# A mixture of experts whose first rows come from the finished table of tokens, and whose weights are split in place

**Profile.** The page is one execution under the profiler, slowest core; times in us unless marked ns, Lnnn a source line. Parts: engine busy times, 40 slices in busy tenths (PEclk is TensorE's granted clock), DMA queues, the critical chain, the costliest instruction groups (busy, mean ns, idle before and its releaser), DMA issues. The chain is left out here.

```text
span 914.2 us, 11718 instructions
## 1 busy us (share of the span) xinstructions
PE 732.6 (80%) x3810; PEld 633.7 (69%) x3813; DVE 436.0 (48%) x901; ACT 250.6 (27%) x521; POOL 527.5 (58%) x498
## 2 busy tenths in 40 slices
PE   2897965466999889979297999792979997929895
PEld 1457855365889787967296879672978796729774
DVE  7677876252563364434333554343335543533342
ACT  2545541120242222223112222231122322311230
POOL 4423688976853585166816761569166716682461
PEclk9599995587999899989698999896989998969997
DMA  7401340233255224441653254516432545163210
GB/s 271 141 18 43 141 138 3 64 90 104 80 213 195 88 89 173 155 149 46 247 172 100 69 193 155 155 39 247 152 117 70 191 162 149 32 245 110 64 45 22
DMA packets 47626, 112.85 MB, mean 123 GB/s; under 512 B 13693, under 2 KB 26884, under 8 KB 45676
## 3 DMA queue, kind: packets, MB, share of 16 engines
q1 hardware_dynamic: 34396, 84.38, 26.5%
q0 software_dynamic: 13200, 28.10, 11.1%
HBM read 53.13 MB, written 23.59 MB: 84 GB/s over the span
## 5 line engine op out<-in xcount | busy, mean ns | idle before, releaser
L1051 PE MATMUL ps<-w_use,act_h 128*128 128x512 f32 (+1 forms) x536 | 211.5, 430 | 11.7 <-DVE act_l L1390 8.4
L817 ACT ACTIVATE sg<-ps 128x384 f32<-128x384 f32 (+3 forms) x160 | 83.8, 524 | 389.5 <-PE ps L1017 389.5
L1402 DVE TENSOR_TENSOR hm<-sg,ps 128x384 f32<-128x384 f32 (+3 forms) x160 | 95.1, 594 | 200.0 <-ACT sg L817 199.1
L634 POOL DMA_INDIRECT out_dram<-part,put x80 | 81.4, 1017 | 177.8 <-DVE part L1421 152.4
L1053 PE MATMUL ps<-w_use,act_l 128*128 128x256 f32 (+1 forms) x536 | 159.5, 298 | 0.0
L623 POOL DMA_INDIRECT part<-out_dram,put x80 | 85.0, 1062 | 98.8 <-DMA out_dram<-part,put 78.9
L1051 PEld LDWEIGHTS ps<-w_use,act_h 128*128 128x128 f32 (+1 forms) x536 | 110.4, 206 | 40.3 <-issue 9.7
L1390 DVE TENSOR_TENSOR act_l<-hm,act_h 128x384 fp32r<-128x384 f32 (+3 forms) x160 | 133.9, 840 | 1.5
L1015 PE MATMUL ps<-xl_short,w_use 128*128 128x384 f32 (+2 forms) x384 | 128.5, 335 | 4.8 <-issue 3.0
L1016 PE MATMUL ps<-xh_short,w_use 128*128 128x384 f32 (+2 forms) x384 | 127.8, 333 | 0.0
L1017 PE MATMUL ps<-xh_short,w_use 128*128 128x384 f32 (+2 forms) x384 | 127.8, 333 | 0.0
(11 more groups left out here) (209 smaller groups left out, 1004.8 us busy)
## 6 DMA issues: line engine op xcount, KB each, us to landing
w_use<-w_next SPq DMA_DIRECT2D x56, 512.0 KB, 3.2
stage<-in_L_ffn_W_dram SPq DMA_DIRECT2D x48, 512.0 KB, 4.2
w_use<-w_next SPq DMA_DIRECT2D x7, 2048.0 KB, 8.9
xs<-in_x_dram SPq DMA_DIRECT2D x4, 1024.0 KB, 11.8
out_dram<-xs SPq DMA_DIRECT2D x4, 1024.0 KB, 4.0
token_rows<-hn SPq DMA_DIRECT2D x4, 1024.0 KB, 6.9
rows<-token_rows,take POOLq DMA_INDIRECT x83, 3.1
part<-out_dram,put POOLq DMA_INDIRECT x80, 2.8
```

Of the source, the lines that this page charges most:

```text
L817: act.activation(sg[f % 2][:, 0:n], p_g[f % 2][:, 0:n], ACT.Silu).then_inc(sg_ready, 1)
L1051: pe.matmul(p_y[t % 2][0:m, :], act_h[:, f, ts], w2_use[:, f, :, :].rearrange("p h d -> p (h d)"), start=(f == 0), stop=False)
L1402: dve.tensor_tensor(hm[f % 2][:, 0:n], sg[f % 2][:, 0:n], p_u[f % 2][:, 0:n], ALU.mult)\
```

**Starting point.**

| what | before |
| --- | --- |
| time, median of 3 runs | 914.11 us (906.51 to 919.64) |
| the profiled execution's own time | 916.05 us |
| its span | 914.2 us |
| TensorE busy (PE) | 732.6 us, 80% |
| GpSimd (POOL) | 527.5 us, 58% |
| VectorE (DVE) | 436.0 us, 48% |
| ScalarE (ACT) | 250.6 us, 27% |
| mean granted clock of TensorE | 0.889 |
| DMA moved | 112.85 MB |
| a gather of 128 token rows | 1.0 us of GpSimd, 3.1 us from issue to landing |

**Computes.**

```python
x = x + depool(layernorm(x), ctx, lens, W_in, b_in, g_res, g_init)
xf = layernorm(x).reshape(T, D)                       # T = 4096
top_v, top_i = top_k(clip(xf @ Wr), 2)
weights = softmax(top_v)
pos = rank of the token among those of its expert;  kept = pos < 1280
xe[expert, pos] = xf[token]
h = silu(xe @ W1[e]) * (xe @ W3[e])
ye = h @ W2[e]
out[token] += weight * kept * ye[expert, pos]
return x + out
```

**Patch.**

- No scatters, no `first_slots`, and no wait on counts: the first expert's first chunk is gathered with `take` as all others are. TensorE makes the whole table ahead of the loop.
- The marks from which the table is made are set by VectorE, three instructions a batch in f16, and not by GpSimd in 32; the marks of batches 0 and 1 within the first stage, those of 2 and 3 at its end.
- `w_next` and its copies are gone. The four pieces of W1 and W3 of the next expert stay in `stage_up` as they are; during LAST, ScalarE casts and VectorE subtracts each of the eight slices straight into `w13_use` after its last use. GpSimd splits the two pieces of W2 into `w2_use` after the last matmul of the expert before.
- The rows of the next expert's FIRST are gathered behind the stores of FIRST, those of SPARE behind the stores of SPARE, those of LAST behind the stores of LAST.

GpSimd's program:

```diff
-            for b in range(B - 1):
-                mark_slots(b)
-                scatter_first(b)
-            scatter_first(B - 1)
...
             pool.wait_ge(tokens_set, 16 * B)
             pool.wait_ge(gates_set, 16 * B)
             pool.wait_ge(take_ready, 1)
-            fetch_tokens(0, SPARE)
-            fetch_tokens(0, LAST)
-            pool.wait_ge(xt_done[FIRST], 1)
-            fetch_tokens(0, FIRST)
-            for b in range(B):
-                pool.wait_ge(scattered[b], SCATTERED)
+            for c in (FIRST, SPARE, LAST):
+                fetch_tokens(0, c)
...
             for e in range(E):
                 if e:
+                    pool.wait_ge(y_done, YT * e)
+                    split(e, UPS)
+                    split(e, UPS + 1)
                     pool.wait_ge(landed, 16 * YT * e)
                 fetch_partial(e, FIRST)
-                if e:
-                    fetch_tokens(e, SPARE)
-                    fetch_tokens(e, LAST)
-                split_next(e + 1, [0])
                 put_partial(e, FIRST)
+
+                fetch_tokens((e + 1) % E, FIRST)
                 pool.wait_ge(landed, 16 * (YT * e + TILES[FIRST]))
                 fetch_partial(e, SPARE)
                 fetch_partial(e, LAST)
-                split_next(e + 1, [1, 2, 3])
                 put_partial(e, SPARE)
-
-                fetch_tokens((e + 1) % E, FIRST)
-                split_next(e + 1, [4, 5])
+                if e + 1 < E:
+                    fetch_tokens(e + 1, SPARE)
                 put_partial(e, LAST)
+                if e + 1 < E:
+                    fetch_tokens(e + 1, LAST)
```

The weights, in the programs of SyncE (out), ScalarE (`cast_slice`, behind Silu and the copy of the step before) and VectorE (`low_slice`):

```diff
-            def take_up(e):
-
-                sp.wait_ge(w_ready, NPIECE * e + 4)
-                for f in range(KF):
-                    sp.wait_ge(gu_done, STEPS * (e - 1) + KF * LAST + f + 1)
-                    sp.dma_start(w13_use[:, f, :, :, :, :]...
...
+                def cast_slice(f):
+
+                    if f == 0:
+                        for n in range(UPS):
+                            act.wait_ge(stage_in[n], 16 * (e + 2))
+                    act.wait_ge(gu_done, STEPS * e + KF * LAST + f + 1)
+                    act.activation(slice_use(f, 0), slice_stage(f), ACT.Copy).then_inc(up_cast, 1)
...
+                        if c == LAST:
+                            cast_slice(f)
...
+                def low_slice(f):
+                    dve.wait_ge(up_cast, KF * e + f + 1)
+                    dve.tensor_tensor(slice_use(f, 1), slice_stage(f), slice_use(f, 0).bitcast(F32), ALU.subtract)\
+                       .then_inc(up_ready, 1)
...
                         if f:
                             low_hidden(c, f - 1, n)
+                            if c == LAST:
+                                low_slice(f - 1)
```

The marks and the start of the loop, in those of TensorE (`tabulate`) and VectorE:

```diff
+        def mark(eng, b):
...
+            eng.tensor_tensor(lo[:, :, :], iota_h[:, :].unsqueeze(1).to_broadcast([P, KJ, P]),
+                              along(at[:, b, 0, :], P), ALU.is_equal).then_inc(hot_ready, 1)
+            eng.tensor_tensor(by_id[:, :, :], iota_h[:, 0:ET].unsqueeze(1).to_broadcast([P, KJ, ET]),
+                              along(at[:, b, 1, :], ET), ALU.is_equal).then_inc(hot_ready, 1)
+            eng.wait_ge(hot_ready, 3 * b + 2)
+            by_k = by_id[:, :, :].rearrange("p (k j) c -> p k j c", k=TOP_K)
+            eng.tensor_tensor(by_k, by_k,
+                              token_v[:, b, :].unsqueeze(1).unsqueeze(3).to_broadcast([P, TOP_K, J, ET]),
+                              ALU.mult).then_inc(hot_ready, 1)
...
             tabulate(0)
             offsets(B - 1)
-            tabulate(1)
-            turn_rows(0, 0, early=True)
+            for b in range(1, B):
+                tabulate(b)
+            turn_rows(0, 0)
...
+            for b in range(B // 2, B):
+                mark_slots(b)
+            weigh_gates()
+            read_table()
+            low_rows(0, 0)
```

More of the change, by code:

```diff
@@ L91, in depool_moe @@
     ROW = D + E
-    ZR = CHUNKS[FIRST][1] // P
     MID = T // 2
@@ L97, in depool_moe @@
     NPIECE = 3 * D * F // (P * PW)
-    NSTAGE = 3
+    UPS = 4
     assert (KD, J, B, E, F, CAP) == (2, 8, 4, 8, PW, 1280) and 0 < NQB <= TAIL
@@ L121, in depool_moe @@
     PAIRS = J // 2
-    first_slots = nc.dram_tensor("first_slots", [CHUNKS[FIRST][1], D], F32).ap()
     tokens = nc.dram_tensor("token_rows", [T, ROW], F32).ap()
@@ L137, in depool_moe @@
         w2_use = sb("w2_use", [P, KF, 2, D], F32R)
[L138 to L142, removed]
+        stage_up = sb("stage_up", [P, UPS, PW])
         counts = sb("counts", [1, E], I32)
@@ L152, in depool_moe @@
         sidx = sb("sidx", [P, TOP_K, J], I32)
-        first_at = sb("first_at", [P, B, J], I32)
         part_i = sb("part_i", [P, 2, KJ], I32)
-        at = sb("at", [P, B, 2, KJ])
+        at = sb("at", [P, B, 2, KJ], F16)
         iota_h = sb("iota_h", [P, P], F16)
-        token_v = sb("token_v", [P, B, J])
+        token_f = sb("token_f", [P, B, J])
+        token_v = sb("token_v", [P, B, J], F16)
         slot_v = sb("slot_v", [P, ET])
@@ L220, in depool_moe @@
         ge = se("ge", [P, 2, S], BF16)
-        zeros = se("zeros", [P, ZR * D])
         iota_s = se("iota_s", [P, S])
@@ L259, in sm @@
             return sb(name, shape, dt, mid)
-        w13_next = sm("w13_next", [P, KF, 2, 2, KD, P], F32R)
-        w2_next = sm("w2_next", [P, KF, 2, D], F32R)
         part = [sm(f"part{c}", [P, TILES[c], D]) for c in range(NC)]
-        mid_gap = sm("mid_gap", [P, 64 * D - 48 * D - YT * D])
+        hn_gap = sm("hn_gap", [P, 32 * D - YT * D])
+        stage_down = sm("stage_down", [P, KF, D])
+        xs_gap = sm("xs_gap", [P, 32 * D - KF * D])
         rows = [None] * NC
@@ L301, in depool_moe @@
         ctx_in_sem = sem("ctx_in")
[L302 to L306, removed]
+        stage_in = [sem(f"stage_in{n}") for n in range(NPIECE)]
         lens_in = sem("lens_in")
@@ L360, in depool_moe @@
         w_hi = sem("w_hi")
-        w13_in = [sem(f"w13_in{f}") for f in range(KF)]
-        w2_in = sem("w2_in")
+        up_cast = sem("up_cast")
+        up_ready = sem("up_ready")
+        down_cast = sem("down_cast")
+        down_ready = sem("down_ready")
         w_ready = sem("w_ready")
@@ L384, in depool_moe @@
         part_in = [sem(f"part_in{c}") for c in range(NC)]
-        first_in = sem("first_in")
         y_half = sem("y_half")
@@ L390, in depool_moe @@
         SMALL = 5 * 16
-        SCATTERED = 16 * J
         STEPS = KF * NC
@@ L398, in piece_src, with piece_dst, piece_stage, slice_use @@
             return w2[e, (n - 4) * F // 2:(n - 3) * F // 2, :].rearrange("(k p) d -> p k d", p=P)
[L400 to L409, removed]
+        def piece_dst(h, n):
+            if n < UPS:
+                return w13_use[:, :, h, n % 2, n // 2, :]
+            return w2_use[:, (n - UPS) * KF // 2:(n - UPS + 1) * KF // 2, h, :]
+        def piece_stage(e, n):
+            if e == 0:
+                m = n % UPS
+                return stage_up[:, m % 2 * KD + m // 2, :].rearrange("p (f c) -> p f c", c=P if m == n else D)
+            return stage_down[:, (n - UPS) * KF // 2:(n - UPS + 1) * KF // 2, :]
+        def slice_use(f, h):
+            return w13_use[:, f, h, :, :, :].rearrange("p v k c -> p (v k) c")
+        def slice_stage(f):
+            return stage_up[:, :, f * P:(f + 1) * P]
+        def mark(eng, b):
+            def along(x, n):
+                return x.unsqueeze(2).to_broadcast([P, KJ, n])
+            lo, by_id = hot_lo[b % 2], hot_id[b % 2]
+            eng.tensor_tensor(lo[:, :, :], iota_h[:, :].unsqueeze(1).to_broadcast([P, KJ, P]),
[7 more added lines that the diff above has]
+                              ALU.mult).then_inc(hot_ready, 1)
         block = ctx.enter_context(nc.Block())
@@ L431, in _, with load_piece @@
                              x[b].rearrange("(p j) d -> p j d", j=J)).then_inc(x_in[b], 16)
[L433 to L445, removed]
+            def load_piece(e, n):
+                if e and n < UPS:
+                    sp.wait_ge(up_ready, KF * e)
+                elif e:
+                    sp.wait_ge(down_ready, 2 * e)
+                elif n >= UPS:
+                    sp.wait_ge(w_ready, n - UPS + 1)
+                dst = stage_up[:, n % 2 * KD + n // 2, :] if n < UPS else piece_stage(e, n)
+                sp.dma_start(dst, piece_src(e, n)).then_inc(stage_in[n], 16)
+            for n in range(3):
+                load_piece(0, n)
+            for n in range(3, NPIECE):
                 load_piece(0, n)
@@ L487, in _ @@
                 keep_tokens(b - 1)
[L488 to L491, removed]
             keep_tokens(B - 1)
@@ L497, in _ @@
                                  gates[:, b, :, :]).then_inc(gates_set, 16)
+            sp.wait_ge(out_set, 16 * B)
             for e in range(1, E):
@@ L500, in _ @@
                     load_piece(e, n)
-                take_up(e)
-                take_down(e)
+            for n in range(UPS):
```

(83 more changed lines are left out.)

**Predicted.** The prediction took TensorE to bound the expert loop, with the gather of token rows its one large wait. Its sum was 914 - 87 (waits) + 3 (start) + 3 (stalls) - 10 (clock) = 823 us, range 800 to 845.

**Outcome.** Run time went down by 13.9%.

| what | before | after |
| --- | --- | --- |
| time, median | 913.07 us (906.51 to 919.64, 4 runs) | 785.92 us (784.8 to 788.49, 4 runs) |
| span of the profiled execution | 914.2 us | 783.1 us |
| first chunk of the first expert starts | 168.1 us | 181.7 us |
| from there to the end: TensorE busy, idle | 615.6, 130.5 us | 584.8, 16.6 us |
| granted clock in that part | 0.91 | 0.99 |

The ratio is 0.861 (95% interval 0.855 to 0.868): faster by 13.9%, 127 us by the medians. They can be split without a remainder. The loop over the experts lost 113.9 us of idle TensorE and 30.8 us of busy TensorE, and it starts 13.6 us later.

The account below looks back on a forecast made before the run.

Parts of the forecast that it names:

- All 86.7 us of waits for rows go: Expert loop after 240 us: TensorE's 11 waits for gathered token rows all vanish once gathers are issued an expert earlier, 86.7 us.
- The start costs 3 us net: Before the first expert's chunks: first transposes about 25 us later, spare chunk's at about 210 for 207.50, net cost 3 us.
- Allow 3 us for new stalls: Last chunk's weight slices, about 0.84 us more in each of VectorE's eight steps, and two batches marked in attention: 3 us cost.
- Half of the clock's 4% comes back, 10 us: TensorE's granted clock, 0.95 in one stretch, 0.91 in the next with waits: half of 4% on about 550 us, 10 us gained.

**Why the prediction was wrong.**

The prediction said 823 us with 800 to 845; it came to 785.92. Direction and main cause were right, the gain was 127 us where 91 was forecast. What failed are the other three terms of its sum. The clock was to give back 10 us and gave 27.5, new stalls were to cost 3 us and some 10 us of stalls went instead, and the start was to cost 3 us and gave up to 6.6.

The main cause, as measured: GpSimd issued the gathers of the next rows too late in its program. With nothing but their places changed, the kernel before went from 910.22 to 809.36 us, 101 of the 124 us between 910.22 and the 785.92 of the changed kernel. The other 23 us are the weights off GpSimd and the new start. The two parts overlap: with the old places put back in the changed kernel it took 834.26 us, so the order is worth 48 us there, and the rest of the change is worth 76 us where the order is the old one. With the time of four splits an expert put back on GpSimd the changed kernel took 810.41 us, 24 us more; that this is close to the 23 us doesn't show that they are the same.

Step by step:

- "All 86.7 us of waits for rows go." Right: from 200 us on, none is left in the changed kernel, and none but the first expert's with the order changed alone. The place given for them, ahead of the spare chunk's transposes and behind landed stores, holds for seven waits with 36.6 us in all. The other four, 50.1 us, stand ahead of the next expert's first chunk, where GpSimd issued the gather behind seven loads, three splits and three stores.
- "The start costs 3 us net." Wrong, and by 9.6 us: the spare chunk's transposes came at 200.91 us, 6.6 us earlier than before, where 210 was forecast. The marks were sized well (5.3 us a batch for 6), but they start sooner: the last batch's places were ready at 154.2 us and not 158.4 (no run shows why), and the start of the first chunk moved by 13.6 us, not 25. The chunk itself then took 19.2 us to the next transposes instead of 39.4: in the kernel before, VectorE set the last batch's marks between its steps, in 32 instructions from 179.0 to 185.1 us, and TensorE then waited 8.68 us for rows. With the old start and only the order changed these transposes came at 204.90 us, so some 2.6 of the 6.6 us are the spread between executions.
- "Allow 3 us for new stalls." Wrong in sign. The stalls of before other than those for rows went too. From the spare chunk of the first expert on, idle TensorE fell by 97.0 us (113.6 to 16.6), 13 us more than 86.7 less the 3 allowed. TensorE's waits for VectorE's low parts and partial sums fell from 11.7 to 1.6 us. The slices of weights that VectorE and ScalarE took over in the last chunk cost TensorE nothing that the waits show: a subtraction took VectorE 0.68 us, not 0.84, in steps of 2.8 us. The 0.84 us was a mean that GpSimd's splits had stretched: the low part of 128x512 took 1.10 us on average in the kernel before, up to 2.88, and 0.69 in the changed one.
- "Half of the clock's 4% comes back, 10 us." This was the largest miss. Busy TensorE fell by 27.5 us in that part (593.1 to 565.6 us for the same matmuls), as the granted clock went from 0.92 to 0.99. The stretch of before taken as the good one, at 0.95, had a wait of 4.25 us for rows in it, and the clock was 0.99 up to that wait, so it was no measure of a loop without waits. With the order of gathers alone the busy time fell by 18 us, so most of the slow time hung on the waits for rows.

The misses add up: 17.5 for the clock, 13 for the stalls and 9.6 for the start are 40 us, and with the 91 forecast they make the 131 us between the spans of the profiled executions.

That GpSimd's work slows VectorE is in no step of the prediction. The Trainium skill, page "SBUF — State Buffer", section "Who interferes with whom", has the two engines share a pair of SBUF ports under an exclusive lock, and says that a VectorE instruction with two SBUF inputs contends with a GpSimd instruction that reads SBUF. The trace with the splits' time put back agrees: VectorE's subtraction of 0.68 us became one of 2.9 us beside GpSimd's of 2.7 us, and the product with an input in PSUM stayed at 0.67 to 0.69. The Trainium skill, page "TensorE: Matmul & The Clock Gate", section "What's actually happening", has two levels of the clock, 1.2 and 2.4 GHz, with the lower after idleness. The trace of the kernel before agrees with that too: behind a wait of 16.07 us the granted clock was 0.50 and a matmul took 0.41 us, and some microseconds on they were 1.00 and 0.28 us.

What stays open in part: how the last 23 us divide (24.5 between the profiled executions). By the traces, 4.0 us of them lie ahead of the transposes of the first expert's spare chunk (at 204.90 us with the new order alone, at 200.91 with the whole change) and 20.5 us behind: 11.1 of idle TensorE and 9.4 of busy. Of the idle part, 9.3 us are waits for VectorE's low part, 10.9 us with the order alone, where that part took 1.20 us on average at 128x512, and 1.6 us in the changed kernel, where it took 0.69. This points to GpSimd's splits holding VectorE up; no run took them away alone under the new order. The copies by DMA were not taken out alone; with the order alone no wait of TensorE names them.

**What to carry to other kernels.**

On an engine that issues DMAs in program order, put each gather as soon as its buffer is free, ahead of every wait and every piece of own work that it does not need: here three moved calls were worth 101 us of 910, and 48 us where GpSimd had four splits an expert less to do. When long waits of TensorE are to be removed, count its slow time behind them as well, and take the price from a stretch without any waits, or else say that there is none to read it from. Work on GpSimd is not free because GpSimd has slack: price it by what it does to VectorE's instructions that run at the same time.

**What was not expected of the hardware.**

- A VectorE subtraction of 128x512 with both inputs in SBUF took 0.68 us, and 2.84 to 2.89 us in the nine cases where a GpSimd subtraction of up to 2.74 us ran beside it. With some 15 us of GpSimd work an expert more, the loop lost 22.7 us: TensorE's waits for VectorE and ScalarE rose from 1.8 to 19.7 us, its busy time by 5.8 us, and no wait for rows came back.
- The share of the DMA engines in the loop rose from 39% to 45% when the order alone was changed, as the same 112.85 MB moved in less time, and the granted clock of TensorE rose with it from 0.91 to 0.96: in these runs it went with TensorE's idle time, not with the traffic.
- VectorE's equality of f16 against a broadcast took 2.29 us for 2048 columns, and 1.49 us for 1280. With the product behind them the marks of a batch took 5.3 us, where GpSimd had taken 19.7 us for those of the first batch, in 32 instructions.
